# Cross-attention with a block-quantised FFN: the weights' quantisation spread over other steps, a second buffer for it, and another order on TensorE and ScalarE

## The edit

The weights' clamp and scale move to the end of VectorE's list and the scale to another step (lag 9); the exponent mask and the magic product move ahead of the statistics. `wM` becomes two buffers, the second in tiles of `hT` that are not yet filled. The exponents are masked on the upper 16 bits alone, and the magic product reads 16-bit values. The three turns of weights, and the hidden turn (lag 17, with a third `hq` buffer), stand at other places in TensorE's and ScalarE's lists; `copy_values` is first on ScalarE. The maxima's `tops` has one buffer, and the activations' block exponents lie in three rows of 6, padded to 7 in `powr`.

```diff
-TURN_H = 16
+TURN_H = 17
-W_TURN0 = 8
-W_TURN1 = 9
-W_TURN2 = 9
+W_SCALE = 9
+W_TURN0 = 10
+W_TURN1 = 10
+W_TURN2 = 11
...
-        tops = sb("tops", [P, 2, HG, GROUPS, 2], F32)
+        tops = sb("tops", [P, HG, GROUPS, 2], F32)
...
-        amax = sb("amax", [P, NB], F32)
-        powr = sb("powr", [P, NB], I32)
-        inv = sb("inv", [P, 2, NB], I32)
-        fac = sb("fac", [P, 4, NB], BF16)
+        amax = sb("amax", [P, 3, 6], F32)
+        powr = sb("powr", [P, 3, 7], I32)
+        inv = sb("inv", [P, 2, 3, 6], I32)
+        fac = sb("fac", [P, 4, 3, 6], BF16)
...
-        hq = sb("hq", [P, 2, D], BF16)
+        hq = sb("hq", [P, 3, D], BF16)
...
-        wM = sb("wM", [P, KINDS, D], BF16)
+        wM_even = sb("wM", [P, KINDS, D], BF16)
+        wM = (wM_even, hT[:, TILES - 2 * KINDS:TILES - KINDS, :])
         wq = wM
-        wpowers = hT[:, TILES - SPARE:, :].rearrange("p t c -> p (t c)").bitcast(F32)
+        wpowers = hT[:, TILES - KINDS:, :].rearrange("p t c -> p (t c)")
...
-                wait(pe, th_free, hiddens_until(step - 1))
+                wait(pe, th_free, hiddens_until(step if kind == 1 else step - 1))
...
-            steps([(SCORE, scores), at(W_TURN1, turn_weights, 1), (TURN_Q, turn_q), at(WEIGH, weigh, 0),
-                   at(W_TURN2, turn_weights, 2), (TURN_K, turn_k), (SCORE, turned_scores),
-                   (SCORE, turn_maxima), (SCORE, mask_turned), (SCORE, subtract_maxima),
-                   at(WEIGH, weigh, 1), at(W_TURN0, turn_weights, 0), (TURN_H, turn_hidden)])
+            steps([(SCORE, scores), at(W_TURN2, turn_weights, 2), (TURN_Q, turn_q), at(WEIGH, weigh, 0),
+                   at(W_TURN0, turn_weights, 0), (TURN_K, turn_k), (SCORE, turned_scores),
+                   (SCORE, mask_turned), (SCORE, turn_maxima), (TURN_H, turn_hidden),
+                   (SCORE, subtract_maxima), at(WEIGH, weigh, 1), at(W_TURN1, turn_weights, 1)])
...
-            steps([(HIDDEN, hidden), at(W_TURN1, copy_weights, 1), (TURN_Q, copy_q),
-                   (NORMALISE, normalise), at(W_TURN2, copy_weights, 2), (TURN_K, copy_k),
-                   (WIDEN_H, widen), (COPY_VALS, copy_values), (TURN_K, scale_mask), (SCORE, copy_maxima), (SCORE, exponentials),
-                   at(W_TURN0, copy_weights, 0), (TURN_H, copy_hidden)])
+            steps([(COPY_VALS, copy_values), (HIDDEN, hidden), at(W_TURN2, copy_weights, 2),
+                   (TURN_Q, copy_q), (NORMALISE, normalise), at(W_TURN0, copy_weights, 0),
+                   (TURN_K, copy_k), (TURN_K, scale_mask), (WIDEN_H, widen), (SCORE, copy_maxima),
+                   (TURN_H, copy_hidden), (SCORE, exponentials), at(W_TURN1, copy_weights, 1)])
...
-                nc.vector.tensor_scalar(wpowers.bitcast(I32),
-                                        wy[:, :, :].rearrange("p k d -> p (k d)").bitcast(I32),
-                                        EXP_FIELD, None, ALU.bitwise_and).then_inc(wM_steps, 1)
+                halves = wy[:, :, :].rearrange("p k d -> p (k d)").bitcast(U16)
+                nc.vector.tensor_scalar(wpowers.bitcast(U16),
+                                        halves.rearrange("p (d t) -> p d t", t=2)[:, :, 1],
+                                        EXP_FIELD >> 16, None, ALU.bitwise_and).then_inc(wM_steps, 1)
...
-            steps([(OUT, reciprocals), (OUT, weigh_outputs), 
-                   (SHIFT2, shifts2), (SCORE, maxima), (SCORE, limit_maxima),
-                   (W_MAXIMA, weight_maxima), (W_FACTORS, weight_factors), (W_CLAMP, clamp_weights), (W_CLAMP, scale_weights),
-                   (OUT, statistics2), (STATS, statistics), (OUT, mean_and_variance2),
-                   (STATS, mean_and_variance), (HIDDEN, hidden_maxima), (SCALE_H, clamp_hidden),
-                   (HIDDEN, hidden_powers), (SCALE_H, scale_hidden), (HIDDEN, hidden_factors),
-                   (W_POWERS, element_powers), (W_POWERS, weight_magic)])
+            steps([(OUT, reciprocals), (OUT, weigh_outputs), (SHIFT2, shifts2), (SCORE, maxima),
+                   (SCORE, limit_maxima), (W_MAXIMA, weight_maxima), (W_FACTORS, weight_factors),
+                   (W_POWERS, element_powers), (W_POWERS, weight_magic), (OUT, statistics2),
+                   (STATS, statistics), (OUT, mean_and_variance2), (STATS, mean_and_variance),
+                   (HIDDEN, hidden_maxima), (SCALE_H, clamp_hidden), (HIDDEN, hidden_powers),
+                   (SCALE_H, scale_hidden), (HIDDEN, hidden_factors), (W_CLAMP, clamp_weights),
+                   (W_SCALE, scale_weights)])
```

More of the change, by code:

```diff
@@ L35 @@
 I32 = mybir.dt.int32
+U16 = mybir.dt.uint16
 ALU = mybir.AluOpType
@@ L198, in attention_phase @@
         h = sb("h", [P, 2, D], F32)
-        amax = sb("amax", [P, NB], F32)
-        powr = sb("powr", [P, NB], I32)
-        inv = sb("inv", [P, 2, NB], I32)
-        fac = sb("fac", [P, 4, NB], BF16)
+        amax = sb("amax", [P, 3, 6], F32)
+        powr = sb("powr", [P, 3, 7], I32)
+        inv = sb("inv", [P, 2, 3, 6], I32)
+        fac = sb("fac", [P, 4, 3, 6], BF16)
+        maxima_of = amax.rearrange("p a b -> p (a b)")[:, 0:NB]
+        powers_of = powr[:, :, 0:6]
+        inv_of = inv.rearrange("p u a b -> p u (a b)")[:, :, 0:NB]
+        fac_of = fac.rearrange("p u a b -> p u (a b)")[:, :, 0:NB]
         z8 = sb("z8", [P, 2, D], FP8)
         zb = sb("zb", [P, 2, D], BF16)
-        hq = sb("hq", [P, 2, D], BF16)
+        hq = sb("hq", [P, 3, D], BF16)
         wraw = sb("wraw", [P, KINDS, D], F32)
@@ L260, in attention_phase @@
         h_ready = sem("h_ready")
+        edge_ready = sem("edge_ready")
         amax_ready = sem("amax_ready")
@@ L287, in turns_until @@
         def turns_until(step):
-            return sum(2 * p + lag <= step for p in range(TILES // 2) for _, lag in TURN_ORDER)
+            return sum(2 * p + lag + (kind == 1) <= step for p in range(TILES // 2) for kind, lag in TURN_ORDER)
         def hiddens_until(step):
@@ L440, in turn_weights @@
                 wait(pe, tw_free, turns_before(i, kind))
-                wait(pe, th_free, hiddens_until(step - 1))
+                wait(pe, th_free, hiddens_until(step if kind == 1 else step - 1))
                 for k in range(NK):
                     mm = nc.tensor.transpose(turnw[:, k * P:(k + 1) * P],
-                                             wq[:, kind, k * P:(k + 1) * P], identb[:, :])
+                                             wq[i % 2][:, kind, k * P:(k + 1) * P], identb[:, :])
                 mm.then_inc(tw_ready, 1)
@@ L452, in turn_hidden @@
                     mm = nc.tensor.transpose(turnh[:, k * P:(k + 1) * P],
-                                             hq[:, n % 2, k * P:(k + 1) * P], identb[:, :])
+                                             hq[:, n % 3, k * P:(k + 1) * P], identb[:, :])
                 mm.then_inc(th_ready, 1)
-            steps([(SCORE, scores), at(W_TURN1, turn_weights, 1), (TURN_Q, turn_q), at(WEIGH, weigh, 0),
-                   at(W_TURN2, turn_weights, 2), (TURN_K, turn_k), (SCORE, turned_scores),
-                   (SCORE, turn_maxima), (SCORE, mask_turned), (SCORE, subtract_maxima),
-                   at(WEIGH, weigh, 1), at(W_TURN0, turn_weights, 0), (TURN_H, turn_hidden)])
+            steps([(SCORE, scores), at(W_TURN2, turn_weights, 2), (TURN_Q, turn_q), at(WEIGH, weigh, 0),
+                   at(W_TURN0, turn_weights, 0), (TURN_K, turn_k), (SCORE, turned_scores),
+                   (SCORE, mask_turned), (SCORE, turn_maxima), (TURN_H, turn_hidden),
+                   (SCORE, subtract_maxima), at(WEIGH, weigh, 1), at(W_TURN1, turn_weights, 1)])
         @block.scalar
@@ L540, in copy_hidden @@
                     act.wait_ge(wM_steps, TILES // 2 * 2)
+                    act.wait_ge(tw_ready, TILES // 2 * KINDS)
                 nc.scalar.activation(hT[:, n, :], turnh, ACT.Copy).then_inc(th_free, 1)
@@ L566, in _ @@
             nc.gpsimd.memset(future_t[:, :, :], 0.0).then_inc(consts_ready, 1)
-            limits = tops.rearrange("p u r g t -> p (u r g t)")
+            limits = tops.rearrange("p r g t -> p (r g t)")
             nc.gpsimd.memset(limits, -MASKED).then_inc(consts_ready, 1)
@@ L570, in _ @@
             nc.gpsimd.affine_select(out=limits, in_=limits, compare_op=ALU.is_ge, fill=3e38, base=P - 2,
-                                    pattern=[[0, 2 * HEADS * 2]], channel_multiplier=-1
+                                    pattern=[[0, HEADS * 2]], channel_multiplier=-1
                                     ).then_inc(consts_ready, 1)
@@ L639, in round_hidden @@
                                         h[:, u, :].rearrange("p (b j) -> p b j", b=NB),
-                                        inv[:, u, :].bitcast(F32).unsqueeze(2).to_broadcast(
+                                        inv_of[:, u, :].bitcast(F32).unsqueeze(2).to_broadcast(
                                             [P, NB, BLOCK]), ALU.mult, saturate=False).then_inc(z_ready, 1)
@@ L659, in round_weights @@
```

(35 more changed lines are left out.)

## What the kernel has to compute

```python
def mha(q, k, v):                      # 32 sequences of 128 x 512, 16 heads of 32, causal
    scores = einsum('bhqd,bhkd->bhqk', qh, kh) / sqrt(hd)
    attn = softmax(where(causal, scores, -10000.0))
    return einsum('bhqk,bhkd->bhqd', attn, vh)

def quantize_mx(x, mfrac, max_norm):   # blocks of 32 along the last axis
    amax = max(abs(xb), axis=-1)
    scale = exp2(floor(log2(amax)) - 2)
    q = xb / scale                     # then each element:
    step = exp2(max(floor(log2(abs(q))), 0) - mfrac)
    return clip(round(q / step) * step, -max_norm, max_norm) * scale

def mx_linear(x, w):                   # q_act: 3 fraction bits, max 7.5; q_w: 1 bit, max 6
    return einsum('bsh,oh->bso', q_act(x), q_w(w))

x = x + mha(layernorm(x), ctx, ctx)
h = layernorm(x)
x = x + mx_linear(silu(mx_linear(h, w_gate)) * mx_linear(h, w_up), w_down)
```

## The kernel as it stood

| | before |
|---|---|
| median of 3 runs | 771.28 us (769.02 to 772.07) |
| profiled execution, its own time | 771.65 us |
| its span | 769.9 us |
| busy over the span: TensorE, VectorE, ScalarE, GpSimd | 709.2, 614.4, 533.4, 440.9 us |
| busy from 100 to 200 us: TensorE, VectorE, ScalarE, GpSimd | 93.95, 82.71, 64.09, 77.37 us |
| busy from 200 to 300 us: TensorE, VectorE, ScalarE, GpSimd | 92.06, 88.24, 69.75, 78.74 us |
| busy from 380 to 400 us: TensorE, VectorE | 6.59, 12.05 us |
| busy from 420 to 760 us: TensorE, VectorE | 334.90, 282.87 us |

### Profiler output for the unedited kernel

The page is one execution under the profiler, slowest core; times in us unless marked ns, Lnnn a source line. Parts: engine busy times, 40 slices in busy tenths (PEclk is TensorE's granted clock), DMA queues, the critical chain, the costliest instruction groups (busy, mean ns, idle before and its releaser), DMA issues. The chain is left out here.

```text
span 769.9 us, 22773 instructions
## 1 busy us (share of the span) xinstructions
PE 709.2 (92%) x8759; PEld 488.1 (63%) x8800; DVE 614.4 (80%) x1425; ACT 533.4 (69%) x887; POOL 440.9 (57%) x451
## 2 busy tenths in 40 slices
PE   3999998999999999899749999999999999999996
PEld 3889887888888788788624444444444444444442
DVE  4568988688988889798558888888888888888886
ACT  4446465666767667675577778777778777777775
POOL 4666798677797777778634444444444444444442
PEclk9989998799999999998659999999999999999999
DMA  5332223232223232211000000000000000000001
GB/s 181 98 99 76 77 73 97 73 98 73 72 81 97 72 99 71 68 44 32 2 1 0 29 15 29 29 28 15 28 29 14 29 28 28 15 29 29 15 28 42
DMA packets 20988, 39.28 MB, mean 51 GB/s; under 512 B 2320, under 2 KB 2448, under 8 KB 20880
## 3 DMA queue, kind: packets, MB, share of 16 engines
q1 hardware_dynamic: 20880, 37.82, 15.0%
HBM read 29.43 MB, written 8.39 MB: 49 GB/s over the span
## 5 line engine op out<-in xcount | busy, mean ns | idle before, releaser
L974 POOL TENSOR_TENSOR fz<-inter,finv 128x512 fp8e4<-128x512 f32 x128 | 151.1, 1181 | 215.2 <-DVE finv L1023 215.2
L956 ACT ACTIVATE fzb<-fz 128x512 bf16<-128x512 fp8e4 x128 | 144.0, 1125 | 0.0
L988 DVE TENSOR_TENSOR inter<-sg,u_ps 128x512 f32<-128x512 f32 x128 | 87.9, 687 | 56.5 <-ACT sg L943 50.2
L912 PE MATMUL g_ps<-gateT,hT 128*128 128x512 bf16 x497 | 130.0, 381 | 2.3 <-PEq L165 1.3
L912 PE MATMUL u_ps<-upT,hT 128*128 128x512 bf16 x499 | 130.4, 381 | 0.7
L963 ACT ACTIVATE iT<-t_ps 128x512 bf16<-128x512 bf16 x128 | 76.4, 597 | 78.4 <-PE t_ps L920 78.4
L930 PE MATMUL y_ps<-downT,iT 128*128 128x512 bf16 x499 | 129.6, 379 | 0.7
L429 PE MATMUL o_ps<-vals,pT 128*128 128x33 f32 x1024 | 127.7, 281 | 2.3 <-issue 2.3
L429 PEld LDWEIGHTS o_ps<-vals,pT 128*128 128x128 f32 x1024 | 124.1, 198 | 6.8 <-issue 3.1
L660 POOL TENSOR_TENSOR wy<-wM,wy 128x512 f32<-128x512 bf16 x48 | 54.5, 1162 | 68.0 <-DVE wM L823 68.0
L516 ACT ACTIVATE pT<-s_ps 128x1024 f32<-128x1024 f32 x64 | 62.0, 1021 | 43.7 <-PE s_ps L416 43.7
(11 more groups left out here) (89 smaller groups left out, 1195.5 us busy)
## 6 DMA issues: line engine op xcount, KB each, us to landing
x<-x_dram SPq DMA_DIRECT2D x32, 256.0 KB, 2.7
ctx<-ctx_dram SPq DMA_DIRECT2D x32, 256.0 KB, 2.9
out_dram<-y SPq DMA_DIRECT2D x32, 256.0 KB, 2.0
wraw<-w_gate_dram SPq DMA_DIRECT2D x16, 256.0 KB, 3.4
wraw<-w_up_dram SPq DMA_DIRECT2D x16, 256.0 KB, 3.8
wraw<-w_down_dram SPq DMA_DIRECT2D x16, 256.0 KB, 4.5
ident<-identity_dram SPq DMA_DIRECT2D x1, 64.0 KB, 1.8
```

What stands on the lines that cost most here:

```text
L912: mm = nc.tensor.matmul(to[:, s, :], hT[:, tile, k * P:(k + 1) * P], w[:, k, cols], start=(k == 0), stop=(k == NK - 1))
L956: nc.scalar.activation(blocks_last(zb[:, s, :]), z8[:, c % 3, :].rearrange("p (b j) -> p j b", b=NB), ACT.Copy).then_inc(zb_ready, 1)
L974: nc.gpsimd.tensor_tensor(z8[:, c % 3, :].rearrange("p (b j) -> p b j", b=NB), inter[:, s, :].rearrange("p (b j) -> p b j", b=NB), inv[:, ...
L988: nc.vector.tensor_tensor(inter[:, s, :], sg[:, s, :], u_ps[:, s, :], ALU.mult).then_inc(inter_ready, 1)
```

## Measured

The edit saved 1.1% of the run time.

The changed kernel takes 763.47 us (median of 6 runs, 761.58 to 765.57) against 771.99 us of the kernel before in the same runs: a ratio of 0.9889, 95% interval 0.986 to 0.9918, so 1.1% or 8.5 us less. Medians here are of all runs and ratios of fast runs alone: some executions of the same kernel come out slower at a lower granted clock, with VectorE's old list three of ten (778.31 to 784.18 us; the other seven have a median of 766.61). The profiled execution of the changed kernel has a span of 759.8 us against 769.9.

What follows compares the result with a forecast made beforehand. VectorE, needing about 20 us a pair, close to TensorE without its waits, was taken to limit attention. Pairs falling from 21.9 to 20.8 to 21 us save 14 to 18 us; about 1 us is added at the end: 755 us, range 744 to 767.

Steps and rivals of the forecast that it cites:

- Direction and range: Whole kernel: 755 us, range 744 to 767; chances 0.82 faster by over 0.5%, 0.13 within, 0.05 slower.
- TensorE's waits for ScalarE and for the scaled weights, worth 24 us at most: Attention: TensorE's named waits of 7.8, 6.4 and 2.2 us in 240 go, 1.5 us a pair over 16 pairs.
- VectorE's work as a fixed sum of 20 us a pair, evened to 10.0 and 10.1: Attention: moving the weights' scaling evens VectorE's steps from 8.3 and 11.8 us, still needing about 20 a pair.
- The exponents in rows of 7 "cost nothing I can see": Attention, VectorE: padding the activations' block exponents to rows of 7 was claimed to add no visible cost.
- the slower one that the prediction gave 0.05: Whole kernel: the outcome of a slower kernel, chance 0.05; its strongest way ended at 781 us.
- The mask of the halves equal to that of whole words, the product a little cheaper: Attention, VectorE: masking halves should about equal the whole words' 0.95 us, the next operation a little cheaper.
- the way to slower: Attention, VectorE: half-word reads double 0.95 us, maxima late in both steps; a pair grows 0.6 us to 22.5, 781 in all.
- 20.8 to 21 us a pair: Attention: time of a pair of steps after the change, 0.9 to 1.1 us less than 21.9, so 14 to 18 us.
- The end, about 1 us more: End of attention: the one more step there should cost about 1 us.

## Afterwards

### Why the prediction was half right

The main cause of the measured outcome, as far as the runs show it, is VectorE's new list: without it the gain is gone. With VectorE's old list put back alone the kernel took 768.75 us (the kernel before took 769.26 in those runs), a ratio of 0.9974 (0.9939 to 1.0009); with the other engines' old lists put back alone, 764.38 us, 0.9933 (0.9901 to 0.9965); the whole change has 0.9889 (0.986 to 0.9918). What more there was to win is in part eaten where VectorE and GpSimd now collide. From 100 to 340 us VectorE's busy time rose from 204.7 to 229.0 us, of which some 7 us are the work of more pairs in the window (an estimate from 22.4 and 21.65 us a pair); the hidden tile's scale alone went from 0.43 to 1.21 us.

How the list shortens the time is shown only in part. Between some 180 and 317 us a pair of steps took 22.4 us before and 21.65 after; but with VectorE's old list it took 21.67 in that stretch, and lost its time elsewhere: its last maxima started 5.4 us later than the changed kernel's. TensorE's clock, which the prediction did not reckon with, may have a part: up to the last maxima TensorE stood at a granted clock of 0.50 (1.2 GHz) for 43.0 us before and for 23.9 after, which by an estimate may hold up to 9.6 of the 14.4 us by which the last maxima came earlier. The kernel before is itself faster when it is granted more: among its runs beside the experiments, the four with a mean clock of 0.962 to 0.964 took 764.66 to 766.56 us and the seven with 0.945 to 0.947 took 770.94 to 776.16; the changed kernel's six runs have 0.960 to 0.964. With VectorE's old list the time at 1.2 GHz was 23.9 us as well, so that list is not what made it rarer; what did is open.

- **Direction and range: right.** Faster was forecast, with 755 us in 744 to 767; measured were 763.47 against 771.99 us. The size was about twice what came (16 us below the 771.28 us known then, against 8.5), and 755 is 771.28 less 16, without the 1 us that the prediction itself put on the end. The 8.5 may be high: beside the experiments the kernel before took 769.26 and 769.88 us, and against those the changed kernel's time would be some 6 us less (an estimate across runs).
- **TensorE's waits for ScalarE and for the scaled weights, worth 24 us at most: gone as forecast, but not shown to be the source of the gain.** They fell from 16.4 (14.2 + 2.2) to 1.1 us in 240 us, and a wait for VectorE of 11.2 us, 1.0 us a pair, took their place. The step took them for free time, but VectorE was late as well. The new order without VectorE's new list gave nothing that can be told from none.
- **VectorE's work as a fixed sum of 20 us a pair, evened to 10.0 and 10.1: this step failed.** It carried durations over from a schedule in which these operations met GpSimd elsewhere. VectorE's busy time in a pair was 19.1 to 19.7 us before (pairs from 214.70 to 304.11 us) and 21.0 to 21.1 in the changed kernel's pairs that lie wholly at 2.4 GHz (207.14 to 228.59 and 250.51 to 293.59 us), so there it is busy 98% of the time. The weights' scale "of 1.64 us" takes 0.95 where GpSimd is out of its way, so 0.7 us of it was waiting already; and the hidden clamp and scale, at 0.31 and 0.43 us before, met GpSimd's rounding in their new neighbourhood and took about 0.59 and 1.21 (means of 100 to 340 us). With GpSimd's rounding cut to 32 of 512 columns the kernel took 747.88 us, so collisions and GpSimd's longer queue together hold some 1.5% back (0.9742 against 0.9889).
- **The exponents in rows of 7 "cost nothing I can see": true, and it missed what they save.** With plain rows in the changed kernel, the first of the small operations took 1.04 us instead of 0.156, and the whole 787.73 us, slower than the kernel before (1.0246, 1.0192 to 1.0299). Without this part the change would have been the slower one that the prediction gave 0.05. In the kernel before the same rows gave nothing clear (0.9954, 0.9909 to 1.0); there these operations take 0.168 us without them and 0.165 with them.
- **The mask of the halves equal to that of whole words, the product a little cheaper: right.** Without a collision the mask takes 0.95 us in either form, and the product 0.56 instead of 0.96. In the changed kernel the mask meets GpSimd, and its mean is 1.26. So the way to slower that was given, halves that double the cost, did not happen.
- **20.8 to 21 us a pair: mis-sized,** 21.65 were measured, a saving of 0.8 us from 22.4, where 0.9 to 1.1 had been forecast from 21.9. The last maxima came 14.4 us earlier, at the low end of 14 to 18; that this agrees may be luck, as the clock, which the forecast left out, may hold up to 9.6 us of it.
- **The end, about 1 us more: mis-sized.** From the last maxima to the FFN's first product it takes 43.0 us instead of 39.3. Six turns of weights start there instead of four, mostly at 1.2 GHz; that they are the cost was not tested. The FFN began 10.7 us earlier.

The collisions can't simply be undone by order. With the exponent mask and the magic product moved behind the hidden stages again VectorE's busy time fell by 20.7 us of 240, and the kernel took 763.8 us, 0.9931 (0.9899 to 0.9964), no better: GpSimd started later, VectorE then waited 8.0 us for its root just ahead of the maxima, and TensorE stood at 1.2 GHz for 30.7 us up to the last maxima instead of 23.9. By the Trainium skill (SBUF — State Buffer, Who interferes with whom) the two engines share a pair of ports, and an operation of VectorE with two SBUF inputs contends with an instruction of GpSimd that reads SBUF. The traces agree: the hidden scale, which has two inputs, ends 0.28 us behind a rounding of GpSimd's and takes 1.27 us instead of 0.43. By the Trainium skill (same page and section) `tensor_reduce` never contends on trn2. The traces agree here too: the hidden maxima take 0.67 us in both kernels, in the changed one beside GpSimd's rounding.

How the gain divides between VectorE's list, the new order and the clock is left open within the figures above, and within VectorE's list the evening of the steps alone, with the mask and product behind the hidden stages, has 0.9931, which can be told neither from 0.9974 nor from 0.9889 within the intervals; whether a layout that takes the hidden scale off the shared ports would bring the 1.5% was not tried.

### What to carry to other kernels

Before moving an operation of VectorE, see what GpSimd does at its old place and at its new one: a duration in a profile holds its waits for the other engine and is no property of the operation. Where two engines are both near full, a wait that is taken away at one of them can come back at the other, as here 10.7 us came for 15.3 that went; ask which engine would have been late next. Before the lengths of steps in two traces are compared, see how long each trace stood at the low clock. Tiny operations that take turns with a long one pay for its length, here 1.04 us instead of 0.156, so lay them out such that they need not.

### What the runs showed of the hardware

- An operation on 16 words a partition took 1.04 us in the mean beside GpSimd's steady work, and 0.156 us in the same place in three rows of 6, padded to 7. The Trainium skill (VectorE: DVE Perf Modes, What auto-detection actually checks) ties the two-port mode of an operation with one source to outermost dimensions that are "both even or equal". A padded destination of three rows beside a plain source would fail that; the trace does not show the mode, so this is inferred. Of three such operations one kept its 0.16 us in plain rows.
- A bitwise mask that reads every second 16-bit half of 1,536 words took 0.95 us, as much as the mask of the whole words.
- GpSimd pays too: two roundings back took 3.18 us beside the weights' scale, 2.28 us without it.
- TensorE's granted clock fell within the busy steps of attention. In the kernel before it fell to 0.50 between 225 and 225.5 us, behind waits of 0.63 and 0.78 us that ended at 223.50 and 224.67, and the 32 score products there took 1.90 us instead of 1.12. In the changed kernel it fell between 231 and 231.5 us, behind a wait of 1.43 us that ended at 228.77; a like wait of 1.44 us, which ended at 207.33, was followed by no fall up to 231 us.
